# Writing out a new order of the steps behind the last exponentials of an attention and expert kernel

## The diff under test

The helper `experts` is gone, and the list behind the last exponentials of the first attention is written out step by step. The steps are the same in kind and number. In the first expert part the turned outputs of attention stand ahead of the first up, turned rows and projection behind the third, the router's down for tile 1 and the last downs of tile 0 one place earlier, and the downs of experts 4 to 7 of tile 1 in a row behind the first two exponentials of the second attention. In the second expert part the weights of tile 0 are turned behind the fourth up and their bias product is behind the sixth, and the lag of the downs is three to five places. In the last place the down of expert 3 stands ahead of the bias product of tile 1.

```diff
--- before.py
+++ after.py
@@ -65,8 +65,6 @@
 
 LEAD, AHEAD = 2, 5
 SHARE = {"s1": 4, "s1_rest": 2, "split_max": 1}
-ROUTER_AT = 8
-LAGS = 3, 4
 
 
 def maxima(i):
@@ -119,30 +117,8 @@
     return steps
 
 
-def experts(ups, lag, beside):
-
-    steps = []
-    apart = sum(FIRST_TILE.values(), []) + [step for more in beside.values() for step in more]
-
-    def down(k):
-        l, e, r = ups[k]
-        pick = [("pick", l, r)] if e == 0 and ("pick", l, r) not in apart else []
-        return pick + [("down", l, e, r)] + ([("tanh", r)] if e < 0 else [])
-
-    for k, up in enumerate(ups):
-        steps += [("up",) + up + (c,) for c in range(HC)]
-        steps += beside.get(k, [])
-        if k >= lag:
-            steps += down(k - lag)
-        if k:
-            steps.append(("halve",) + ups[k - 1])
-        steps += beside.get(k + 0.5, [])
-    steps.append(("halve",) + ups[-1])
-    return steps, [x for k in range(len(ups) - lag, len(ups)) for x in down(k)]
-
-
 def program():
-    both, parts, last = tuple(range(QT)), range(len(CHUNKS)), UNITS - 1
+    both, parts = tuple(range(QT)), range(len(CHUNKS))
     splits = [("split", n) for n in range(len(SPLITS))]
     steps = [("warm", 24, 0), ("norm", "q", both), ("root", "q", both), ("finish", "q", both), ("turn", "q", both), ("keys0", 0), ("query0",)]
     steps += [("keys0", n) for n in parts[1:]] + [("values", 0, 0), ("values", 0, 1)]
@@ -153,31 +129,53 @@
         steps += [step] + beside.get(n, [])
     ahead = maxima(1)[:AHEAD]
     steps += ahead[:3] + [("values", 1, 0), ("put_max", 0)] + ahead[3:] + [("values", 1, 1)]
-    steps += attention0(splits)
-
-    steps += [("weigh", last, PAIRS - 1), ("keep_out", last), ("silu_table",)]
-    qk = lambda k: [("qk", k, c) for c in parts] + [("max1", k)]
-    order = [(0, e, r) for r in range(QT) for e in range(EXPERTS)]
-    order.insert(ROUTER_AT, (0, -1, 1))
-    ups, downs = experts(order, LAGS[0], {
-        0: [("turn_out", last // 2)], 1: [("turn_attn", 1)], 2: [("project", 1), ("norm", "m0", (1,))], 3: [("root", "m0", (1,))],
-        3.5: [("turn_we", 0, 0)], 4.5: [("finish", "m0", (1,))], 5.5: [("bias2", 0, 0)], 6.5: [("turn", "m0", (1,))],
-        10.5: [("norm", "a1", (0,))], 11.5: [("root", "a1", (0,)), ("pick", 0, 1)], 12.5: [("finish", "a1", (0,))],
-        14: [("turn", "a1", (0,)), ("turn_we", 0, 1)], 15: [("query1", 0), ("bias2", 0, 1)],
-        15.5: [("qk", 0, 0)], 16: [("qk", 0, 1)], 16.5: [("qk", 0, 2), ("qk", 0, 3), ("max1", 0)]})
-    steps += ups + [("exp1", 0, c) for c in parts] + downs
-    steps += [("norm", "a1", (1,)), ("root", "a1", (1,))] + [("turn_p", 0, c) for c in parts]
-    steps += [("weigh1", 0, 0), ("sum1", 0), ("finish", "a1", (1,)), ("turn", "a1", (1,)), ("weigh1", 0, 1), ("query1", 1)]
-    steps += [("weigh1", 0, 2), ("out1", 0), ("norm", "m1", (0,)), ("root", "m1", (0,))] + qk(1) + [("finish", "m1", (0,))]
-    steps += [("exp1", 1, c) for c in parts] + [("turn", "m1", (0,)), ("turn_p", 1, 0), ("turn_p", 1, 1), ("gate", 0)]
-    steps += [("turn_p", 1, 2), ("turn_p", 1, 3), ("sum1", 1), ("exp_gate", 0), ("weigh1", 1, 0)]
-    order = [(1, e, r) for r in range(QT) for e in range(EXPERTS)]
-    ups, downs = experts(order, LAGS[1], {
-        0: [("weigh1", 1, 1)], 1: [("weigh1", 1, 2), ("pick", 1, 0), ("out1", 1)],
-        2.5: [("norm", "m1", (1,))], 3.5: [("root", "m1", (1,))], 4: [("finish", "m1", (1,))], 5: [("turn_we", 1, 0)],
-        6: [("turn", "m1", (1,)), ("bias2", 1, 0)], 7: [("gate", 1)], 8: [("exp_gate", 1)], 10: [("pick", 1, 1)],
-        13: [("turn_we", 1, 1)], 15: [("bias2", 1, 1)]})
-    return steps + ups + downs
+    steps += attention0(splits)[:-2]
+
+    up = lambda l, e, r: [("up", l, e, r, c) for c in range(HC)]
+    return steps + [
+        ("weigh", 7, 5), ("weigh", 7, 6), ("keep_out", 7), ("pick", 0, 0), ("silu_table",), ("turn_out", 3),
+        *up(0, 0, 0),
+        *up(0, 1, 0),
+        *up(0, 2, 0), ("turn_attn", 1), ("halve", 0, 0, 0), ("project", 1), ("halve", 0, 1, 0), ("norm", "m0", (1,)), ("halve", 0, 2, 0),
+        *up(0, 3, 0), ("root", "m0", (1,)), ("turn_we", 0, 0), ("down", 0, 0, 0),
+        *up(0, 4, 0), ("finish", "m0", (1,)), ("down", 0, 1, 0), ("halve", 0, 3, 0),
+        *up(0, 5, 0), ("down", 0, 2, 0), ("halve", 0, 4, 0),
+        *up(0, 6, 0), ("turn", "m0", (1,)), ("down", 0, 3, 0), ("halve", 0, 5, 0),
+        *up(0, 7, 0), ("down", 0, 4, 0), ("bias2", 0, 0), ("halve", 0, 6, 0),
+        *up(0, -1, 1), ("down", 0, 5, 0), ("halve", 0, 7, 0),
+        *up(0, 0, 1), ("down", 0, 6, 0), ("halve", 0, -1, 1), ("down", 0, 7, 0),
+        *up(0, 1, 1), ("norm", "a1", (0,)), ("halve", 0, 0, 1), ("down", 0, -1, 1), ("tanh", 1),
+        *up(0, 2, 1), ("root", "a1", (0,)), ("halve", 0, 1, 1), ("finish", "a1", (0,)), ("pick", 0, 1),
+        *up(0, 3, 1), ("down", 0, 0, 1), ("halve", 0, 2, 1), ("down", 0, 1, 1),
+        *up(0, 4, 1), ("halve", 0, 3, 1),
+        *up(0, 5, 1), ("turn_we", 0, 1), ("turn", "a1", (0,)), ("down", 0, 2, 1),
+        *up(0, 6, 1), ("halve", 0, 4, 1), ("query1", 0), ("down", 0, 3, 1), ("halve", 0, 5, 1), ("bias2", 0, 1), ("qk", 0, 0),
+            ("halve", 0, 6, 1), ("qk", 0, 1),
+        *up(0, 7, 1), ("qk", 0, 2), ("qk", 0, 3), ("max1", 0), ("halve", 0, 7, 1), ("exp1", 0, 0), ("exp1", 0, 1), ("down", 0, 4, 1),
+            ("down", 0, 5, 1), ("down", 0, 6, 1), ("down", 0, 7, 1), ("norm", "a1", (1,)), ("exp1", 0, 2), ("exp1", 0, 3),
+            ("turn_p", 0, 0), ("root", "a1", (1,)), ("turn_p", 0, 1), ("turn_p", 0, 2), ("turn_p", 0, 3), ("finish", "a1", (1,)),
+            ("weigh1", 0, 0), ("turn", "a1", (1,)), ("weigh1", 0, 1), ("query1", 1), ("sum1", 0), ("weigh1", 0, 2), ("out1", 0),
+            ("norm", "m1", (0,)), ("qk", 1, 0), ("qk", 1, 1), ("qk", 1, 2), ("root", "m1", (0,)), ("qk", 1, 3), ("max1", 1),
+            ("exp1", 1, 0), ("finish", "m1", (0,)), ("exp1", 1, 1), ("turn", "m1", (0,)), ("turn_p", 1, 0), ("exp1", 1, 2),
+            ("exp1", 1, 3), ("turn_p", 1, 1), ("gate", 0), ("turn_p", 1, 2), ("exp_gate", 0), ("weigh1", 1, 0),
+        *up(1, 0, 0), ("sum1", 1), ("pick", 1, 0),
+        *up(1, 1, 0), ("turn_p", 1, 3), ("weigh1", 1, 1), ("weigh1", 1, 2), ("halve", 1, 0, 0), ("out1", 1), ("norm", "m1", (1,)),
+        *up(1, 2, 0), ("halve", 1, 1, 0), ("root", "m1", (1,)),
+        *up(1, 3, 0), ("down", 1, 0, 0), ("turn_we", 1, 0), ("finish", "m1", (1,)), ("halve", 1, 2, 0),
+        *up(1, 4, 0), ("halve", 1, 3, 0),
+        *up(1, 5, 0), ("bias2", 1, 0), ("down", 1, 1, 0),
+        *up(1, 6, 0), ("halve", 1, 4, 0), ("down", 1, 2, 0), ("turn", "m1", (1,)),
+        *up(1, 7, 0), ("halve", 1, 5, 0), ("halve", 1, 6, 0), ("down", 1, 3, 0), ("gate", 1), ("halve", 1, 7, 0),
+        *up(1, 0, 1), ("halve", 1, 0, 1), ("down", 1, 4, 0), ("exp_gate", 1),
+        *up(1, 1, 1), ("down", 1, 5, 0), ("pick", 1, 1),
+        *up(1, 2, 1), ("halve", 1, 1, 1), ("down", 1, 6, 0),
+        *up(1, 3, 1), ("down", 1, 7, 0), ("halve", 1, 2, 1),
+        *up(1, 4, 1), ("down", 1, 0, 1),
+        *up(1, 5, 1), ("halve", 1, 3, 1), ("down", 1, 1, 1),
+        *up(1, 6, 1), ("turn_we", 1, 1), ("halve", 1, 4, 1), ("halve", 1, 5, 1), ("down", 1, 2, 1),
+        *up(1, 7, 1), ("down", 1, 3, 1), ("halve", 1, 6, 1), ("bias2", 1, 1), ("down", 1, 4, 1), ("halve", 1, 7, 1), ("down", 1, 5, 1),
+            ("down", 1, 6, 1), ("down", 1, 7, 1),
+    ]
 
 
 ON_A = {"keys0", "turn", "query0", "s1", "s1_rest", "turn_out", "turn_attn", "project", "down", "turn_we",
```

## What the kernel has to compute

```python
def attention0(q, k, v): ...      # 16 heads of 8, 256 queries, 1601 keys
def ffn0(x):                      # router: silu(x @ rw1 + rb1) @ rw2 + rb2, top 2 of 8, softmax of the two
    for e in range(8):
        out += we[:, None] * (silu(x @ w1[e] + b1[e]) @ w2[e] + b2[e])
def attention1(q, k, v, side): ... # one head of 128, scores plus beta * side
def ffn1(x):                      # gate: softmax(x @ w_gate.T), top 2 of 8
    h = gelu(einsum('td,edh->teh', x, W1) + b1)
    out = einsum('ted,te->td', einsum('teh,ehd->ted', h, W2) + b2, cw)
x = x + tanh(g_xattn[0]) * attention0(layernorm(x), ctx, ctx)   # x 256 x 128 a core, ctx 1601 x 128
x = x + tanh(g_ffn[0]) * ffn0(layernorm(x))                     # 8 experts, hidden 512
x = x + tanh(g_xattn[1]) * attention1(layernorm(x), ctx, ctx, side)
x = x + tanh(g_ffn[1]) * ffn1(layernorm(x))
```

## Where the time went without the edit

| what | us |
|---|---|
| time, median of 3 runs | 179.04 (178.53 to 179.49) |
| the profiled execution's own time | 178.98 |
| its span (cores 173.3 to 177.2) | 177.2 |
| PE busy | 159.6 (90%) |
| DVE busy | 144.0 (81%) |
| ACT busy | 115.3 (65%) |
| POOL busy | 113.4 (64%) |
| chain that ended last, by engine | PE 65%, DVE 18%, ACT 7%, issue 5% |

### Its profile

The page is one execution under the profiler, slowest core; times in us unless marked ns, Lnnn a source line. Parts: engine busy times, 40 slices in busy tenths (PEclk is TensorE's granted clock), DMA queues, the critical chain, the costliest instruction groups (busy, mean ns, idle before and its releaser), DMA issues.

```text
span 177.2 us, 5527 instructions; the slowest of 8 cores (173.3 to 177.2 us)
## 1 busy us (share of the span) xinstructions
PE 159.6 (90%) x2240; PEld 109.5 (62%) x2240; DVE 144.0 (81%) x357; ACT 115.3 (65%) x251; POOL 113.4 (64%) x103
## 2 busy tenths in 40 slices
PE   7697999999999999899986799795999969989994
PEld 5453364455454545454543698794868659969993
DVE  1579988997989998999759768879977676688994
ACT  3073349887788877797987496587276083858860
POOL 2429209999999999999999557375111104687650
PEclk9999999999999999999999789999999988999999
DMA  5945599997523453230000000000000000000000
GB/s 107 202 125 125 156 322 337 292 320 246 175 37 154 119 181 112 76 115 0 6 4 0 0 4 0 4 4 2 0 4 0 2 0 4 0 4 0 4 19 15
DMA packets 4968, 14.50 MB, mean 82 GB/s; under 512 B 1056, under 2 KB 2160, under 8 KB 4912
## 3 DMA queue, kind: packets, MB, share of 16 engines
q1 hardware_dynamic: 4192, 13.09, 24.2%
q0 software_dynamic: 464, 0.87, 2.2%
q10 hardware_dynamic: 288, 0.20, 0.6%
HBM read 12.40 MB, written 0.13 MB: 71 GB/s over the span
## 4 chain that ended last, share of the span: by engine, by line
PE 65%; DVE 18%; ACT 7%; issue 5%; POOL 2%; DMA 2%; DVEq 0%; POOLq 0%; ACTq 0%
PE pO L756 13%; PE pA L804 9%; PE pB L742 8%; PE pA L711 8%; PE pB L786 7%; PE pO L847 4%; PE pB L675 3%; DVE mxp L980 3%; DVE probs L1027 2%; ACT staging L592 2%; DMA xin<-in_x 2%; PE pA L835 2%; DVE rz L1038 2%; ACT probs L579 2%; DVE sc L1078 2%
## 5 line engine op out<-in xcount | busy, mean ns | idle before, releaser
L980 DVE TENSOR_REDUCE mxp<-pA 128x1 f32<-128x512 f32 x96 | 59.7, 683 | 3.3 <-PE pA L711 2.4
L579 ACT ACTIVATE probs<-pB 128x1024 f32<-128x1024 f32 (+1 forms) x56 | 53.6, 964 | 11.5 <-PE pB L742 11.0
L592 ACT ACTIVATE staging<-pB,rest 128x128 f32<-128x128 f32 x132 | 36.9, 377 | 15.8 <-PE pB L786 15.8
L510 POOL TENSOR_SCALAR probs<-staging 128x512 f16<-128x512 f32 x33 | 25.1, 766 | 22.6 <-ACT staging L592 20.4
L756 PE MATMUL pO<-probs,vst 128*9 128x128 f32 (+1 forms) x832 | 33.0, 274 | 1.0 <-ACT probs L579 0.7
L804 PE MATMUL pA<-w2hi,probs 128*128 128x128 f16 (+1 forms) x264 | 26.7, 218 | 1.5 <-DVE probs L1027 1.3
L1027 DVE SCALAR_TENSOR_TENSOR probs<-staging,probs 128x512 f16<-128x512 f32 x33 | 25.6, 778 | 2.6 <-POOL probs L510 2.2
L786 PE MATMUL pB<-y16hi,w1hi 128*128 128x128 f16 x132 | 24.8, 225 | 0.9 <-ACT staging L592 0.9
L756 PEld LDWEIGHTS pO<-probs,vst 128*9 128x9 f32 (+1 forms) x832 | 17.2, 89 | 13.5 <-issue 5.4
L711 PE MATMUL pA<-kst,qst 64*128 64x512 f16 x96 | 23.7, 381 | 2.0 <-DMA qst<-sc 1.1
L786 PE MATMUL pB<-y16lo,w1hi 128*128 128x128 f16 x132 | 24.7, 224 | 0.0
(11 more groups left out here) (168 smaller groups left out, 258.4 us busy)
## 6 DMA issues: line engine op xcount, KB each, us to landing
staging<-in_w_split SPq DMA_DIRECT2D x9, 768.0 KB, 8.0
sc<-in_side SPq DMA_DIRECT2D x2, 800.5 KB, 15.1
ctxT<-in_ctxT SPq DMA_DIRECT2D x3, 256.0 KB, 6.0
kst<-khi SPq DMA_DIRECT2D x6, 100.1 KB, 6.8
staging<-in_w_split SPq DMA_DIRECT2D x1, 528.0 KB, 5.5
staging<-in_w_split SPq DMA_DIRECT2D x1, 516.0 KB, 3.5
staging<-in_w_split SPq DMA_DIRECT2D x1, 512.0 KB, 3.5
rest<-in_rest POOLq DMA_DIRECT2D x1, 429.5 KB, 4.9
```

The costliest lines, as they stand in the source:

```text
L510: pool.tensor_scalar(hid16[k][0], hid[k], HID_SCALE[l], 0.0, ALU.mult, ALU.add).then_inc(hid_hi, 1)
L579: act.activation(halves[0], halves[1], ACT.Exp, scale=SIDE_SCALE ** 2 * HD ** -0.5).then_inc(b_done, 1)
L592: last = act.activation(hid[(n - 1) % HIDS][:, cols], bank[:, cols], ACT.Silu if l == 0 else ACT.Gelu, scale=UNSCALE, bias=rb1[:, c:c + 1] ...
L980: v.reduce_max(mxp[i % 2][:, h, c:c + 1], bank[:, 0:CHUNKS[c][1]], axis=AX.X).then_inc(a_done, 1)
```

## Forecast, written ahead of the run

TensorE was taken as close to full behind the last exponentials, leaving only short gaps and the tail to win: 0.6 + 0.7 + 0.4 = 1.7 us, giving 177.3 us, a range of 175.7 to 179.2 us.

## Timing with the edit

Run time went down by 1.1%.

The new order takes 177.61 us in the median of 6 runs, the kernel before, timed together with it, 179.31 us; the ratio is 0.9893 with a 95% interval of 0.9854 to 0.9931. Ratios and counts of cores here leave out the executions in which one die was slower at a lower clock, such as one of 188.29 us with four cores at 0.82 to 0.85. The profiled execution took 176.27 us, with a span of 174.4 us on its slowest core.

A forecast was written before the change was run, and what follows sets the result against it.

The forecast's parts named there:

- The gap in the first expert stage: TensorE's 1.88 us gap at 120 to 125 us: only 0.6 us won, as VectorE is nearly full and keeps its work.
- The gap in the second expert stage: TensorE's 0.88 us gap at 155 to 160 us: root ahead of a cast and weights turned earlier win 0.7 us.
- The tail: After the last halving: three VectorE additions follow instead of four, since expert 4's stands ahead of it; 0.4 us less.
- The gap in the second attention: TensorE's gap of 1.7 us in the second attention: untouched, since the order around the scores is the same.
- The way to the other side: Early up products delay turned rows, four second products find banks full: 0.5 to 1 us each, 180.2 us; slower 0.12.

## Looking back

### Why the prediction was right in its sum and wrong in its terms

The forecast was 177.3 us, from 179.04 us, faster by 1.7 us; measured were 177.61 us against 179.31 us, 1.7 us between the medians, and a ratio of 0.9893 (0.9854 to 0.9931), which is 1.9 us. The main cause: the new order takes away waits that arose because VectorE and GpSimd work their steps in the given order, so that a step that was ready stood behind one that was late. All in all that is worth 3.4 us on cores at full clock (a median span of 174.0 us before, 170.6 us after; also 3.4 us between the traces, from the last values product on). Single changes to the kernel before show 1.6 to 1.7 us of it: 1.0 us in the first expert part, 0.6 to 0.7 us in the second. For the rest it is inferred from the rows.

Part of the gain comes back on the slowest core through the new start, in which three up products stand ahead of the turned attention rows. It makes the begin of the first expert part dear at low clock, and the low clock lasts longer there; with it 24 of 40 cores were at a mean granted clock of 0.985 or less, against 66 of 392 in the runs of before (3 of 8 in its profiled execution). The new kernel with TensorE's start of before has 8 of 32 such cores and a ratio of 0.983 (0.9748 to 0.9912), 0.6% or 1.1 us better, timed at another time and so rough.

- The gap in the first expert stage, said to be worth 0.6 us since VectorE's work stays: the direction was right, the size too small. On full-clock cores the stretch from the last values product to the first scores of the second attention fell from 27.4 to 25.9 us. The reason given, the router's product and the first tile's end a slot earlier, was not the main one: with nothing changed but the root of the layer norm put behind the cast of expert 2 on GpSimd, 1.0 us of the 1.5 us came (a ratio of 0.993). The sum had taken TensorE's short waits one by one and missed the one cast that stood behind a root waiting for the layer norm (0.60 us of waiting and 0.93 us of root ahead of it). What brings the other 0.5 us stays open.
- The gap in the second expert stage, said to be worth 0.7 us because the root goes ahead of a cast and the weights are turned earlier: TensorE's idle time from the first to the last up product did fall by 0.7 us (0.88 to 0.15 us), but the step that was to bring it failed. The root ahead of the cast, alone, cost 1.2 us (a ratio of 1.0207): the layer norm was not there yet, and GpSimd waited 1.42 us with the cast behind it. Norm and root together cost 0.5 us. The turned weights alone won 0.3 us of the stretch and nothing of the time. Only the joint order, halving, add, norm, halving and finished rows, each behind nothing that is later, won 0.6 us, with the turned weights 0.7 us. From the second maximum of the attention on, the stretch won 1.3 us; the other half of that gain came with the order of the down products and halvings and with the last turned probabilities behind the second up product, and which of them carries it stays open.
- The tail, said to be worth 0.4 us: the stretch from the last up product to the last addition fell from 4.66 to 4.42 us, as one addition less stands behind the last halving. The reason was right. The size was 0.2 us, as the last addition then waits 0.29 us for TensorE.
- The gap in the second attention, said to be 1.7 us and untouched: the largest wait there, 1.31 us for the turned rows, is the same in both kernels. But from the first scores to the second maximum 0.4 us was won (15.75 to 15.34 us), a small term that was left out.
- The way to the other side, three up products ahead of the turned rows with the projection right behind them, was named at 0.5 to 1 us and left out of the sum. It came true, on the cores at low clock. Put alone into the kernel before, it costs nothing at full clock (11.1 us from the last values product to tile 1's turned rows, as before) and made the kernel slower by 1.4% (1.0084 to 1.019). With 3.4 us of half clock in this place three of its cores took 12.2 to 12.6 us for the stretch, where a core of before with the same 3.4 us took 11.1 us. At the lower of the two levels, 1.2 GHz against 2.4 GHz, three up products took 3.84 us where they take 2.01 us, and the turned rows, the norm and GpSimd's root waited behind them. That TensorE's clock falls in this place in both kernels was not seen in the forecast at all, though the core that it read has it. Its row from 100 to 105 us gives the clock as 0.66:

```profile
100.00:105.00 5.00, 4.59 (x50) 4.49 (x51) 3.43 (x14) 4.97 (x17) 1.41 (x2) 0.66 0.01 3
```

So the sum came near by luck: the order won twice what was forecast (3.4 us and not 1.7 us), and a loss of about 1.5 us, by the difference of 3.4 and 1.9 us, was not in it.

That a step waits behind a late one on its own engine can be read from the rows. With the root a place ahead in the second expert part, the cast of expert 2 began 3.5 us behind the add of the attention's output (152.13 and 148.63 us), against 1.8 us in the kernel before (149.60 and 147.78 us), though ScalarE had made its input by 150.37 us. That the queues act so is what the Trainium skill says in "PSUM — Partial Sum Buffer", section "Engine vs sequencer instructions": the queues of ScalarE, VectorE and GpSimd are strictly first in, first out. The rows agree.

What the runs show of the clock: with the new start, half clock in this place lasted 6.8 us on 12 of 24 profiled cores, and without it never more than 3.4 us (23 of 64 cores), also where the start was all that had been changed (3 of 8 cores against none). What TensorE did before: it waited for the router's halves, up to 2.1 us on cores of before and up to 2.2 us on cores of after, and then for the kept output, 0.8 to 1.2 us in the new kernel, where it is at most 0.42 us with an up product ahead. The Trainium skill, "TensorE: Matmul & The Clock Gate", section "What's actually happening", has the clock fall when TensorE has been idle and rise when it has been busy. The longer wait fits that, but no run changed the wait by itself, so that it is the reason stays open, and so does why some cores get half clock there and others none.

### What to carry to other kernels

When several engines walk one list of steps, ask of each engine's queue what stands behind the step that waits, not only what waits: a short step on an idle engine (a root of 0.9 us) can hold up a cast that the busiest engine needs, and moving it ahead helps only if its input is there by then. Try such moves together with the steps that feed them: moving that root alone cost 2% here, while moving it with the add, the norm and the finished rows won 0.4%. And judge an order at both clocks: where the clock tends to fall, keep the products that others wait for ahead of bulk products (here the new kernel with its old start was 0.6% faster), and compare cores of equal granted clock before reading a change in the slowest.

### What the runs showed of the hardware that was not expected

A stretch of half clock can be free. In the kernel before, the stretch of 11.1 us behind the values products took 11.1 us at full clock (1.7 us of TensorE idle) and with 3.4 us of half clock (0.4 us idle). With the new start put alone into that kernel it still takes 11.1 us at full clock, but 12.2 to 12.6 us with 3.4 us of half clock. In the new kernel it takes 9.1 us at full clock, and 11.4 us on its slowest core, where the clock was low for 6.3 us of it.

Over a whole run a core at a mean clock of 0.98 was 2.4 us slower than one at full clock before (176.4 and 174.0 us), 3.5 us slower after (174.1 and 170.6 us), and 2.5 us slower in the new kernel with the old start (173.0 and 170.5 us, on 7 and 13 cores). So the same loss of clock costs more with the new start, and not with the fuller order as such. Some of each difference lies ahead of the changed part, where the order is the same: in the profiled executions cores at about 0.98 cost 1.2 us of it from the last values product on before (78.2 and 77.0 us), and 1.8 to 2.9 us after (75.4 to 76.5 and 73.6 us).
